# The sum over the states by 64x64 quarters of the array, read back in 64-partition pieces

**Profile.** The page is one execution under the profiler, slowest core; times in us unless marked ns, Lnnn a source line. Parts: engine busy times, 40 slices in busy tenths (PEclk is TensorE's granted clock), DMA queues, the critical chain, the costliest instruction groups (busy, mean ns, idle before and its releaser), DMA issues. The chain is left out here.

```text
span 21216.4 us, 219693 instructions
## 1 busy us (share of the span) xinstructions
PE 14863.9 (70%) x68704; PEld 7313.5 (34%) x68800; DVE 12641.2 (60%) x17596; ACT 7701.9 (36%) x10354; POOL 2716.4 (13%) x1028
## 2 busy tenths in 40 slices
PE   5776767767677676776767767677676776767767
PEld 3333333333333333333333333333333333333333
DVE  7556474664746647466474664746647466474664
ACT  3333433334333343333433334333343333433333
POOL 2011020110201102011030110301103011030110
PEclk8887878878788787887878878788787888878888
DMA  0100101001010010100101001010010100101001
GB/s 19 21 12 11 22 2 21 12 11 21 2 21 12 11 21 2 21 12 11 21 2 21 12 11 21 2 21 12 11 21 2 21 12 11 21 2 25 8 11 22
DMA packets 133492, 294.89 MB, mean 14 GB/s; under 512 B 15603, under 2 KB 17651, under 8 KB 131907
## 3 DMA queue, kind: packets, MB, share of 16 engines
q1 hardware_dynamic: 132342, 280.37, 7.5%
HBM read 183.23 MB, written 94.43 MB: 13 GB/s over the span
## 5 line engine op out<-in xcount | busy, mean ns | idle before, releaser
L1032 POOL TENSOR_TENSOR arena<-arena 128x1152 f32<-128x1152 f32 x1024 | 2716.2, 2653 | 17698.2 <-DVE arena L865 17698.2
L960 DVE TENSOR_REDUCE arena<-PS 128x1 f32<-128x384 f32 (+2 forms) x7872 | 3686.9, 527 | 1567.0 <-PE PS L554 892.3
L476 PE MATMUL PS<-arena,W 128*128 128x288 f32 x8192 | 2972.2, 520 | 809.2 <-POOL arena L1032 492.3
L737 ACT ACTIVATE arena<-PS 128x768 f32<-128x768 f32 (+2 forms) x3456 | 2629.3, 781 | 2076.2 <-PE PS L586 1718.2
L554 PE MATMUL PS<-arena 96*128 96x384 bf16 (+2 forms) x9216 | 2744.4, 362 | 698.0 <-DMA arena<-parts_dram 299.0
L682 ACT ACTIVATE arena<-arena,a_neg 128x576 f32<-128x576 f32 x2048 | 1475.6, 767 | 3388.1 <-DVE arena L865 3191.6
L476 PEld LDWEIGHTS PS<-arena,W 128*128 128x128 f32 x8192 | 1901.8, 244 | 1713.7 <-POOL arena L1032 837.7
L604 PE MATMUL PS<-arena 128*32 128x384 f32 (+2 forms) x13824 | 2192.7, 490 | 89.6 <-DVE arena L998 66.5
L586 PE MATMUL PS<-arena 99*128 99x384 bf16 (+2 forms) x9216 | 2161.8, 325 | 0.0
L554 PEld LDWEIGHTS PS<-arena 96*128 96x128 bf16 x9216 | 907.0, 101 | 2328.1 <-DVE arena L960 1226.1
L486 PE MATMUL PS<-arena,CB 96*128 96x288 bf16 x2048 | 469.1, 314 | 1729.9 <-DVE cen L838 579.7
(11 more groups left out here) (162 smaller groups left out, 15278.6 us busy)
## 6 DMA issues: line engine op xcount, KB each, us to landing
arena<-parts_dram SPq DMA_DIRECT2D x576, 288.0 KB, 9.6
parts_dram<-arena SPq DMA_DIRECT2D x288, 288.0 KB, 8.6
arena<-arena SPq DMA_DIRECT2D x576, 4.5 KB
outT<-result_sb SPq DMA_DIRECT2D x16, 576.0 KB, 3.3
W<-params SPq DMA_DIRECT2D x1, 6039.0 KB
arena<-consts SPq DMA_DIRECT2D x1, 2240.0 KB
arena<-xT SPq DMA_DIRECT2D x16, 116.0 KB
arena<-params SPq DMA_DIRECT2D x1, 1024.0 KB
```

Of the source, the lines that this page charges most:

```text
L476: x = mm(PS[:, 2 * u + q, 0:TQ], identf, outs[:, r % OUTS, u, q * TQ:(q + 1) * TQ], start=(n == 0), stop=(n == NS - 1))
L737: A(wts[n % 4][:, :, s:C3], PS[:, SCORE_BANKS[n]:SCORE_BANKS[n] + 2, s:C3], ACT.Exp).then_inc(S["weights"], 1)
L960: nc.vector.tensor_reduce(max3[:, pair, qb, j, c:c + 1], PS[:, MAX_BANK[m], 0:cols], AX.X, ALU.max).then_inc(S["max_read"], 1)
L1032: nc.gpsimd.tensor_tensor(outs[:, r % OUTS, :, :], state[:, r % 3, :, :], cc, ALU.mult).then_inc(S["out_ready"], 1)
```

**Old kernel.**

| | us | share of the span |
|---|---|---|
| median of the runs | 21217.92 | |
| profiled execution, span | 21216.4 | |
| TensorE matmul busy | 14863.9 | 70% |
| VectorE busy | 12641.2 | 60% |
| ScalarE busy | 7701.9 | 36% |
| GpSimd busy | 2716.4 | 13% |

**Task.**

```python
dbc = xs @ Wx
...
delta = jax.nn.softplus(dt @ Wdt + bdt)
dA = jnp.exp(delta[..., None] * A)
dBu = (delta * xs)[..., None] * Bc[:, :, None, :]

def step(hs, inp):
    dA_t, dBu_t, C_t = inp
    hs = dA_t * hs + dBu_t
    return (hs, jnp.einsum('bdn,bn->bd', hs, C_t))
...
y = jnp.transpose(ys, (1, 0, 2)) + xs * Dsk
return y * jax.nn.silu(z) @ Wo
```

**Patch.** Each 128x128 identity matmul is cut into four with 64 rows and 64 columns of the identity. Quarter (i, u) takes products of the 64 partitions i of channel half u and puts them into partitions 64u and up of bank 2i + q. The sum comes out with its channels placed otherwise, and VectorE reads it in four instructions of 64 partitions in place of two of 128. The waits for the products, and for the banks at the start of a sum, move ahead of the matmuls that spread C; behind the last step a small bf16 identity matmul into bank 6 precedes each of the last three sums.

```diff
--- before.py
+++ after.py
@@ -465,16 +465,22 @@
                     pe.wait_ge(S["dt_read"], b * PER["dt_read"] + 2 * l + 2)
                     pe.wait_ge(S["zs_ready"], b * PER["zs_ready"] + 2 * l + 2)
 
+                    def products_ready(r):
+
+                        pe.wait_ge(S["out_ready"], b * PER["out_ready"] + r + 1)
+                        if r % NS == 0 and r > 0:
+                            pe.wait_ge(S["y_read"], b * PER["y_read"] + r // NS)
+
                     def accumulate(r):
 
-                        k, n = (r // NS) % 2, r % NS
-                        pe.wait_ge(S["out_ready"], b * PER["out_ready"] + r + 1)
-                        if n == 0 and r > 0:
-                            pe.wait_ge(S["y_read"], b * PER["y_read"] + r // NS)
-                        for u in range(U):
-                            for q in range(2):
-                                x = mm(PS[:, 2 * u + q, 0:TQ], identf, outs[:, r % OUTS, u, q * TQ:(q + 1) * TQ],
-                                       start=(n == 0), stop=(n == NS - 1))
+                        n = r % NS
+                        for q in range(2):
+                            for i in range(2):
+                                rows = slice(64 * i, 64 * i + 64)
+                                for u in range(U):
+                                    x = mm(PS[64 * u:64 * u + 64, 2 * i + q, 0:TQ], identf[rows, 64 * i:64 * i + 64],
+                                           outs[rows, r % OUTS, u, q * TQ:(q + 1) * TQ],
+                                           start=(n == 0), stop=(n == NS - 1))
                         x.then_inc(S["y_sum"], 1)
 
                     for r in range(32 * l, 32 * l + 32):
@@ -488,6 +494,8 @@
                         x.then_inc(S["b_bcast"], 1)
                         if r > 0:
                             pe.wait_ge(S["c_copied"], b * PER["c_copied"] + r)
+                        if r >= 32 * l + LAG:
+                            products_ready(r - LAG)
                         for q in range(2):
                             x = mm(PS[:, 6 + q, 0:TQ], pick[:, NS + n, :], bc_parts[0:96, t0 + q * TQ:t0 + (q + 1) * TQ],
                                    start=True, stop=True)
@@ -495,6 +503,9 @@
                         if r >= 32 * l + LAG:
                             accumulate(r - LAG)
                     for r in range(32 * l + 32 - LAG, 32 * l + 32):
+                        pe.wait_ge(S["c_copied"], b * PER["c_copied"] + 32 * l + 32)
+                        products_ready(r)
+                        mm(PS[:, 6, 0:P], ident, ident, start=True, stop=True)
                         accumulate(r)
                     pe.wait_ge(S["gated"], b * PER["gated"] + 2 * l + 2)
                     pe.wait_ge(S["y_read"], b * PER["y_read"] + 2 * l + 2)
@@ -842,11 +853,13 @@
 
                         t0 = (m % 2) * TH
                         dve.wait_ge(S["y_sum"], b * PER["y_sum"] + NS * (m + 1))
-                        for u in range(U):
-                            x = stt(gate[:, u, t0:t0 + TH].rearrange("p (q t) -> p q t", q=2),
-                                    xs[:, u, t0:t0 + TH].rearrange("p (q t) -> p q t", q=2),
-                                    w("d_skip")[:, 2 * l + u:2 * l + u + 1], PS[:, 2 * u:2 * u + 2, 0:TQ],
-                                    ALU.mult, ALU.add)
+                        for i in range(2):
+                            rows = slice(64 * i, 64 * i + 64)
+                            for u in range(U):
+                                x = stt(gate[rows, u, t0:t0 + TH].rearrange("p (q t) -> p q t", q=2),
+                                        xs[rows, u, t0:t0 + TH].rearrange("p (q t) -> p q t", q=2),
+                                        w("d_skip")[rows, 2 * l + u:2 * l + u + 1],
+                                        PS[64 * u:64 * u + 64, 2 * i:2 * i + 2, 0:TQ], ALU.mult, ALU.add)
                         x.then_inc(S["y_read"], 1)
                         dve.wait_ge(S["y_read"], b * PER["y_read"] + m + 1)
                         tt(gate[:, :, t0:t0 + TH], gate[:, :, t0:t0 + TH], zs[:, :, t0:t0 + TH], ALU.mult).then_inc(S["gated"], 1)
```

**Predicted.** VectorE was taken to fill the loop steps, so only 64 reads of the sum count; 13 us (middle), 48 us (end) and about 40 us (clock) sum to 100 us, giving 21315 us, range 21195 to 21470 us.

**Effect.** About level: a run takes 0.2% more time than it did.

The changed kernel took 21253.15 us, the median of 19 runs (21225.26 to 21274.53), against 21209.67 us (21186.10 to 21231.34) for the kernel before: a ratio of 1.002, with a 95% interval of 1.0013 to 1.0026. It is slower by 43.5 us, or some 28 to 55 us by that interval.

What follows compares the result with a forecast made beforehand.

Steps and rivals of the forecast that it cites:

- the middle of the layers: Mid-layer sum and read: start 1.5 us later, C's spreading up to 0.7, sum 1.7 to 2.1 shorter: +0.4 us, 32 times, 13 us.
- their ends: Layer end: 1.5 us more reading, 0.1 to 0.5 us saved, less about 0.3 for the extra matmul: +1.5 us, 48 us.
- TensorE's clock: Output projection behind the sums: clock may rise later with shorter sums; half of 4 us at stake 64 us, counted about 40.
- the loops hide TensorE's sum: In the loops VectorE fills a step of about 5.4 us and TensorE waits, so a cheaper sum shortens nothing.
- a read costs as much on 64 partitions as on 128: VectorE's read of the sum, 64 times: halved partitions leave the columns, so four take about 3.1 us, 1.5 us more.
- four quarters run at once: TensorE's sum of 16 quarters: about 2.1 us with four at once at half clock, about 1.1 us at full clock.

**Why the prediction was right in direction and too high.**

The main cause of the slowdown is VectorE's read. With the kernel's attentions left out, reading the sum in four 64-partition instructions instead of two, and nothing else, cost 87.5 us; the quarter sums alone, with the old read, gained 41.6 us; the whole change cost 53.9 us. In the whole kernel the change cost 43.5 us (28 to 55), where about 100 were counted: 13 us for the middle of the layers, 48 for their ends, 40 for TensorE's clock.

- The step that failed is the clock: "With shorter sums it may rise later; half of the 4 us at stake would be 64 us, and I count about 40 us." The loss at the output projection was sized well, 3.04 us per element or 49 us without attentions (45 in the whole kernel's profiles). But it is not a loss to the end, as the forecast took it to be. Later stages fall into fewer stretches at the lower clock: one layer norm's mean, 40 us behind a projection, went from 3.75 to 2.20 us. Without attentions all other stages together gave back 3.40 us per element, 54 us, so nothing was left of the clock's term; in the whole kernel's profiles the other Mamba stages gave back 1.50 us per element, 24 us, which leaves about 21. Without this term the forecast would have been 61 us.
- That this is no matter of the quarters alone, two runs show. With the longer read and the old sums no projection took less than 5.7 us either, where before they took 4.14 to 5.83. And with TensorE kept busy in front of the projection that of the first layer was back at 4.14 us, but the variance right behind took 4.00 us in place of 2.70, and the kernel became only about 28 us faster.
- The premise of that term was one row: the projection of 4.14 us. In the kernel before many projections took 5.83 us already, so that their average was 4.77 us in the first layer and 5.20 in the second.
- The middle of a layer was forecast at +0.4 us and came out, from the read's start to the next drive, at +0.46 us in the first layer and +0.80 in the second: 20 us in all (23 without attentions), where 13 were forecast.
- The end was forecast at +1.5 us, since the remaining sum was to shorten by 0.1 to 0.5 us less 0.3 us for the extra matmul. The wait for that sum became 0.83 and 0.81 us shorter, the extra matmul included, so the end cost 0.94 us: 30 us, not 48. Without attentions that wait became only 0.43 us shorter per layer, and the end cost 42 us.
- That the loops hide TensorE's sum held: a step stayed at 5.37 us, although the sum fell to 2.20 us.
- That a read costs as much on 64 partitions as on 128 held: 814 ns against 806 ns each. A read was forecast 1.5 us longer and came out 1.76 us longer, 113 us over 64 reads; with the read alone changed it was 1.57 us, since there two of its instructions overlap the one before. The Trainium skill, "VectorE: DVE Perf Modes", section "Why `tensor_reduce` can't reduce along partition axis", says that each partition is a lane of its own that streams along the free dimension; these two durations agree with that.
- That four quarters run at once held, and at the lower clock the sum took the 2.1 us forecast for that case (2.20). The Trainium skill, "TensorEngine Tiling (Array Packing)", describes 64x64 as four independent tiles and warns under "PSUM Bottleneck" that tiling does not speed up the emptying of PSUM; here the sum in the middle of a layer fell from 4.18 to 2.20 us, and its read was no faster but rose from 1.5 to 3.3 us, which agrees.
- Left open: in the whole kernel's profiles the Mamba stages account for some 70 us, and the times for 43 us. Two profiles of the unchanged kernel differ by 50 us in the stages behind Mamba, and eight unused VectorE instructions per element made the kernel slower by 0.07% to 0.25% for no reason that the trace gave. Without the attentions the time rose by 53.9 us, within the interval of the whole kernel's.

**What to carry to other kernels.**

Before a matmul is split to use more of the array, look at who reads its result: a read costs by its columns, so a result that has to be read in half the partitions doubles the reader's time, and the reader may be the engine that sets the end. Where TensorE's clock moves between two levels, a stage that loses to the clock is no loss yet; sum the stages up to the next long wait. And where an effect of 0.2% drowns in a stage that varies by itself, leave that stage out of both kernels and time them again.

**What was not expected of the hardware.**

- Sixteen records of 64x64 quarters in f32 over 288 columns took 1.20 us at the higher clock and 2.20 us at the lower; eight records of 128x128 took 2.21 us at the higher and up to 4.18 us at mostly the lower. In the trace four quarters start 7 ns apart, and the next four, at the lower clock, 0.48 us behind them: four run at once.
- Changing between the quarters and the bf16 matmuls of 128 columns that spread B and C costs a short pause. At the lower clock the first matmul that spreads B starts 0.62 us behind the start of the last quarter, where it started 0.48 us behind the last 128x128 matmul; the quarters start 0.37 us behind the last matmul that spreads C, and those matmuls follow each other at 0.19 us. That is 0.14 and 0.18 us; at the higher clock both are 0.09 us. The quarters' weights are loaded only as the matmul before them ends: in the middle of the first layer at 236.72, with C's matmuls running from 236.15 for 0.64 us.
- Of four VectorE reads of PSUM, one that reads the same partitions as the one before it starts 0.71 us behind it, before its 0.78 us are over; one that reads other partitions starts some 0.01 us behind its end. Four took 3.10 us with two such overlaps and 3.27 to 3.30 us with none.
- With the cheaper sum the granted clock was 0.50 in the first half of a layer's steps and 0.53 in most of the second, where it had moved between the two levels and averaged 0.79 and 0.86.
- The stages behind Mamba, the attentions with their transfers above all, took 50 us more in one profile of the unchanged kernel than in another, 0.2% of the whole, and the Mamba stages 30 us less.
